# A four-layer attention block on one core: the value bias of self attention is loaded earlier, and filler matmuls are added to the first layer's attention

**Profiler page.** One profiled execution on the slowest core, in us unless ns is written; L12 is line 12 of the kernel. 1 busy time (PEld: TensorE's weight loads), 2 busy tenths in 40 slices (PEclk: granted clock), 3 DMA queues, 4 the chain that ended last, 5 costly groups with the idle time before them and its releaser, 6 DMA issues. The chain is left out here.

```text
span 4046.2 us, 85569 instructions
## 1 busy us (share of the span) xinstructions
PE 3643.4 (90%) x35190; PEld 1247.7 (31%) x35252; DVE 3396.8 (84%) x3314; ACT 2799.8 (69%) x4037; POOL 229.6 (6%) x196
## 2 busy tenths in 40 slices
PE   6796899999999969999999998599869999999997
PEld 2363222222222232222222222255422222222222
DVE  4434999999999659999999995599879999999981
ACT  0441588888888816888888886255418888888885
POOL 3000000000000000000000000244300000000000
PEclk9657799999999968999999999699859999999998
DMA  3103012111111311011011012400011101111100
GB/s 106 50 2 57 22 29 30 17 28 30 19 26 18 68 40 30 16 30 30 16 30 30 16 18 62 80 6 5 3 39 28 30 16 30 30 21 25 30 3 9
DMA packets 60005, 118.34 MB, mean 29 GB/s; under 512 B 11618, under 2 KB 51746, under 8 KB 54370
## 3 DMA queue, kind: packets, MB, share of 16 engines
q1 hardware_dynamic: 56196, 110.19, 14.9%
q10 hardware_dynamic: 3456, 3.15, 0.3%
HBM read 84.95 MB, written 28.26 MB: 28 GB/s over the span
## 5 line engine op out<-in xcount | busy, mean ns | idle before, releaser
L1859 DVE TENSOR_REDUCE chunk_max<-max_scores 128x2 f32<-128x988 f32 (+1 forms) x2496 | 2787.0, 1177 | 122.0 <-PE max_scores L1707 82.9
L1838 ACT ACTIVATE probs<-scores 128x512 f32<-128x512 f32 (+1 forms) x3231 | 2453.2, 808 | 459.1 <-PE scores L1733 434.2
L1760 PE MATMUL values_sum<-probs,values 128*9 128x256 f32 x19584 | 1367.7, 382 | 0.0
L1733 PE MATMUL scores<-queries,key_ring 49*128 49x512 bf16 x4800 | 1226.6, 384 | 44.5 <-ACT probs L1838 12.1
L1707 PE MATMUL max_scores<-key_ring,queries 48*128 48x494 bf16 (+1 forms) x4992 | 979.7, 391 | 161.0 <-DVE chunk_max L1859 105.5
L1760 PEld LDWEIGHTS values_sum<-probs,values 128*9 128x9 f32 x19584 | 374.7, 89 | 758.0 <-issue 570.4
L1707 PEld LDWEIGHTS max_scores<-key_ring,queries 48*128 48x128 bf16 x4992 | 240.4, 94 | 853.0 <-DVE chunk_max L1859 528.9
L1733 PEld LDWEIGHTS scores<-queries,key_ring 49*128 49x128 bf16 x4800 | 305.2, 94 | 636.3 <-ACT probs L1838 546.3
L1392 ACT ACTIVATE probs<-scores 128x512 f32<-128x512 f32 x256 | 138.5, 592 | 106.0 <-PE scores L1344 106.0
L1811 ACT ACTIVATE values<-scores 128x512 f32<-128x512 f32 (+2 forms) x45 | 25.1, 565 | 209.3 <-PE scores L1717 195.6
L1418 DVE TENSOR_REDUCE chunk_max<-max_scores 128x1024 f32 (+1 forms) x128 | 154.9, 1213 | 8.8 <-PE max_scores L1300 8.7
(11 more groups left out here) (205 smaller groups left out, 1637.4 us busy)
## 6 DMA issues: line engine op xcount, KB each, us to landing
key_ring<-k_parts SPq DMA_DIRECT2D x96, 300.2 KB
key_ring<-k_parts SPq DMA_DIRECT2D x96, 200.1 KB
key_ring<-k_parts SPq DMA_DIRECT2D x96, 100.1 KB
k_parts<-queries SPq DMA_DIRECT2D x72, 128.0 KB, 2.4
o_whole<-values_sum_s SPq DMA_DIRECT2D x45, 128.0 KB, 8.0
queries<-q_rows SPq DMA_DIRECT2D x8, 672.0 KB, 9.5
k_parts<-k_part SPq DMA_DIRECT2D x36, 128.0 KB, 2.4
context<-in_ctx_t SPq DMA_DIRECT2D x1, 3202.0 KB, 17.2
```

Source lines behind the costliest of these rows:

```text
L1733: return pe.matmul(sc[:, g % 3, :], keys(rows, h, P * t, P * (t + 1)), qb[rows, q], start=True, stop=True)
L1760: mm = pe.matmul(acc[32 * b:32 * b + WV, 0:QBLOCK], vb[rows, h, t, :], pr[rows, slot, QBLOCK * (b % 2):QBLOCK * (b % 2 + 1)], start=(t == ...
L1838: act.activation(pr[:, a % RING:a % RING + b - a, :], sc[:, a % 3:a % 3 + b - a, :], ACT.Exp)\
L1859: dve.tensor_reduce(mx[:, h % 2, c, :, j], mxb[:, w % 2, :, 0:width], AX.X, ALU.max)\
```

**Starting point.**

- median of 3 runs: 4050.84 us (4049.95 to 4052.11)
- profiled execution: 4047.96 us, span of its instructions 4046.2 us
- mean granted clock of TensorE: 0.927
- PE busy: 3643.4 us, 90% of the span
- DVE, ACT, POOL busy: 3396.8 us (84%), 2799.8 us (69%), 229.6 us (6%)

**Computes.**

```python
scores = jnp.einsum('bhid,bhjd->bhij', q, kf) * DH ** (-0.5)
probs = jax.nn.softmax(jnp.where(mask[None, None], scores, -1e+30), axis=-1)
o = jnp.einsum('bhij,bhjd->bhid', probs, vf)
...
V = (v_in @ wv + bv).reshape(Bq, Tk, NUM_HEADS, HEAD_DIM)
```

**Patch.** Two edits. In `turn` of the first layer's attention, after its waits and before its transposes, PE does eight matmuls with the bf16 identity as stationary and `mean_w` read as bf16 (128 x 256) as moving operand. They write columns of `pt_own` that the transposes then overwrite; nothing reads their result.

In self attention the value bias is loaded once (128 x 128 f32), in SP's list of `query_terms`, ahead of its waits, into the first 128 columns of `o_raw`. `key_value_terms` no longer loads it, and its add reads the same 128 columns for all four tiles. The semaphore is one that outlives the phase.

```diff
@@ windowed_attention, turn
                     pe.wait_ge(turned_copied, 2 * n)
+                for _ in range(8):
+                    pe.matmul(pt_own[:, 0:2 * P], k.ident_b[:], k.mean_w[:].bitcast(BF16), start=True, stop=True)
                 for t in range(4):
@@ query_terms (new argument early=())
         def _(sp):
+            for name, dst, src in early:
+                sp.dma_start(dst, src).then_inc(k.arrived[name], 16)
             for p, ready in enumerate((high, middle, low)):
@@ key_value_terms (argument vbias in place of bv_row)
-        vbias = sb("v_bias", [P, TPI, C])
-        bias_loaded = sem("bias_loaded")
@@ SP
-            if bv_row is not None:
-                for t in range(TPI):
-                    sp.dma_start(vbias[:, t, :], bv_row.partition_broadcast(P)).then_inc(bias_loaded, 16)
+            sp.wait_ge(k.arrived["v_bias"], 16)
@@ DVE
-                dve.wait_ge(bias_loaded, 16 * TPI)
+            dve.wait_ge(k.arrived["v_bias"], 16)
-                dve.tensor_tensor(vf[0:tk, b, :], vps[b][0:tk, :], vbias[0:tk].rearrange("p t n -> p (t n)"), ALU.add)\
+                dve.tensor_tensor(vf[0:tk, b, :].rearrange("p (t n) -> p t n", t=TPI),
+                                  vps[b][0:tk, :].rearrange("p (t n) -> p t n", t=TPI), vbias[0:tk, :].unsqueeze(1).to_broadcast([tk, TPI, C]), ALU.add)\
@@ program
+            vbias = o_raw[:, 0:C]
+            k.arrived["v_bias"] = k.ctx.enter_context(k.nc.semaphore("arrived_v_bias"))
-            query_terms(k, hn, k.w["L3_xattn_sa_wq"], v["L3_xattn_sa_bq"], q_rows, qb, k.self_rows, whole=True)
+            query_terms(k, hn, k.w["L3_xattn_sa_wq"], v["L3_xattn_sa_bq"], q_rows, qb, k.self_rows, whole=True,
+                        early=[("v_bias", vbias, d["bv_sa"].partition_broadcast(P))])
-                            d["bv_sa"], k_self, vb)
+                            vbias, k_self, vb)
```

More of the change, by code:

```diff
@@ L972, in gated_ffn, with query_terms @@
                                                       in1=cols(k.x, n), op0=ALU.add, op1=ALU.add))
-def query_terms(k, src, w, bias, q_rows, rows_of, rest_fetched, whole=False):
+def query_terms(k, src, w, bias, q_rows, rows_of, rest_fetched, whole=False, early=()):
     nc = k.nc
@@ L1057, in load_query_rows, with key_value_terms @@
                         q_rows[half, :, lo:hi].rearrange("r h n -> r (h n)"))
-def key_value_terms(k, src, tk, ni, wk, bk, wv, bv_row, k_parts, vb):
+def key_value_terms(k, src, tk, ni, wk, bk, wv, vbias, k_parts, vb):
     nc = k.nc
```

**Predicted.** PE at its lower clock was taken to bound the first layer's attention, DMA of `v_bias` self attention's start. Profiled 4047.96 us - 12 (filler) - 7.5 (bias) = 4028.5, plus 2.9 for the median: 4031; 8 in 10 from 4010 to 4072.

**After the run.** Run time stayed within half a per cent, down by 0.27%.

| | before | after |
|---|---|---|
| median (lowest to highest, runs) | 4047.45 us (4033.4 to 4052.11, 11) | 4034.96 us (4027.22 to 4039.59, 11) |
| ratio, 95% interval | | 0.9973 [0.9964, 0.9982] |
| profiled execution | 4047.96 us | 4035.97 us |
| mean granted clock | 0.927 | 0.937 |

The change makes the kernel faster by 0.27%, some 11 us. The forecast was 4031, with 4010 to 4072 around it. By the two traces the whole gain is 12.0 us, and both places that the prediction priced have moved. But one of its terms is off by 7 us: 19.5 us were forecast, and 11 to 12 came. That the time is only 4 us from the forecast is partly luck. The forecast started from 4050.84, a median of 3 runs, and the 11 runs above put the kernel before at 4047.45, 3.4 us lower.

What follows compares the result with a forecast made beforehand.

Steps and rivals of the forecast that it cites:

- Swings, from the filler: First layer's attention: filler lifts the clock, which falls again each step; 60% of time at the upper clock, six steps -11 us.
- the prediction's formula: Attention step at mixed clocks: 1 / (0.6/11.9 + 0.4/19.35) = 14.1 us, against 15.93 before.
- the copies' chain: Attention: masking, maxima, exponentials and ACT's copy of the turned tile, 6.9 us after the scores, not shortening with the clock.
- the other half step: Attention at the upper clock: `values` 1.1, filler 0.86, `turn` 0.95, `scores` 2.0, in all 4.9 us.
- The tail: Last four half steps of the first layer's attention: some -1 us in the sum.
- a warm tail: Last four half steps at the upper clock: 4.1 us each instead of 5.26, with the last values some -4.5.
- cold filler: Last four turns at the lower clock: one filler hidden by a 2.79 us wait, three cost 1.71 each, 5.1 us.
- The bias: Self attention's start: the early bias load moves the chain of adds from 2582.05 to 2574.5; -7.5 us, bounds -4 and -8.5.
- what is late next: Self attention after the bias edit: last `k_self` store, ACT's and POOL's value pieces, query rows; all before the new end.
- The rival that the bias was hidden anyway: Rival 4, self attention: query rows land later than thought; 3 to 4 us less gained; no chance of its own.
- The first rival: Attention's clock stays at 0.50, transposes and tiled `values` not counting; filler only cost, +18.1 in all, 4069 us; chance 0.36.
- The third: Attention's clock rises early and stays up, also over the wait for the copies: -30 - 7.5, 4013 us; chance 0.17.

**Why the prediction was right and wrong.**

**Swings, from the filler: right in kind.** With the filler the clock rose; each edit alone showed that it is the filler, and it fell again in each step as foreseen. The half steps ranged from 5.5 to 7.8 us; none was at the 9.7 that the prediction expected between the fast ones. In the steady part -11 us was forecast and -11.6 came. That agreement has two errors in it which cancel. The share of time at the upper level was taken as 60% and was 71% over the same six steps. The step at the upper level was taken as 11.9 us and is 12.41 where it is seen undisturbed (the kernel with the wait filled). By the prediction's formula these two give 13.9 us a step, and 14.0 were measured. Of the 12.41, the copies' chain is as priced (229.46 - 222.58 = 6.88 us, forecast 6.9), the other half step is 222.58 - 217.05 = 5.53 us and not 4.9. The term mis-sized in it is `scores`, half of 3.94 = 2.0 by the prediction and 227.40 - 224.93 = 2.47 by the trace: its rows don't halve with the clock. For the same reason PE's wait is 1.27 us, where 1.9 was forecast.

**The tail: wrong.** The sum gave the last four half steps -1 us, from a warm tail of -4.5 and a cold one of +5.1 by the same clock share as in the steady part. They came to +5.8. The prediction had seen the wait for the copies that opens the tail, but not drawn the conclusion that it drops the clock just there: at 276.1 us it is down, and the three turns that follow, each with a wait of 1.17 us, never lift it. The 5.1 of cold filler was right, and confirmed by the kernel without filler in the tail, -4.9; the step that failed was to use one mean share for two stretches with different waits. The other 0.9 us of the 5.8 are the opening wait, which grew from 2.79 to 3.74 since PE reaches it sooner. Together they took half of the filler's gain. A rise in the tail is not impossible, as two of the other kernels had one; the sum had no term for either case.

**The bias: right in place, smaller in size.** The chain of adds did move by 7.5 us: from the memset to the add 10.87 us before, 2572.84 - 2569.47 = 3.37 after. But `any_key` gained 6.4 of them: the idle time ahead of it grew from 4.34 to 5.48 us. The view of waits of SP from 2570 to 2586 us after (who waits, for whom, total, times, longest in us) and the landing times of the key stores say why:

```profile
SPq L1108 <- DMA k_self<-k_part: 2.6, 1, 2.6
```

```profile
L1109 SPq DMA_DIRECT2D k_self<-k_part x6: 538/544/567, 2572.5 to 2580.7; - x6
...
DMA to landing us min/median/max: 2.3/3.0/6.8
```

Line 1108 is SP's wait, ahead of a store of the second batch, for the store of the same part of the first batch. That first store goes out at 2572.49 beside the query rows and takes 6.8 us, to 2579.3. Only then does SP issue the second batch's three stores, one behind the other from 2579.39, and the last of them goes out at 2580.7, 1.25 us after its piece was ready (2577.88 + 1.57 = 2579.45). Before, the first store took even longer, 8.1 us from 2574.13, but it was done at 2582.2, ahead of DVE's second batch, and the last store left at 2588.7 with its piece (2588.66). With the bias alone the wait is 3.6 us and the idle time 6.54: both one more. So 1.1 us were lost where the sum had 0, through a wait in SP's list that the prediction had not listed among what is late next. That the first store is slow because it shares the transfers with the query rows, as the prediction named, fits the times, but no run moved the rows or took that wait away. From the first `v_product` to `any_key` 13.0 us were forecast, and 2584.93 - 2570.81 = 14.12 measured. The rival that the bias was hidden anyway would have left 3.5 to 4.5 us of gain; the traces have 6.4, and 5.3 with the bias alone, and the query rows landed 9.8 us after their issue, not later than before.

**The reason for the rise: only partly right.** The prediction took a dense row of `values`, filler and `turn` as the cause and bf16 matmuls as its core. That the place of the filler matters is borne out by the filler among the scores, which did far less. That `values` must be part of the row is refuted by the first rise, which came before the first `values` in six kernels of seven. That the core must be bf16 matmuls is refuted by the transposes, and four fillers did at least as well as eight. The first rival, no rise at all, did not come, and its reason about transposes didn't hold here. The third, that the clock stays up, isn't what this change does, but is what happens once the wait is filled too.

What stays open: when a rise comes in the tail (it did with transposes and with four fillers, one profiled run each, and not in the two traces with eight), whether filler holds the clock by its own work or by shortening the wait, and whether the kernel before has the rise by itself in some executions. Its 73 runs reach from 4028.94 us at a mean clock of 0.936 to 4053.57 at 0.926; the profiled one, at 0.927, has no rise, and the quickest ones left no trace.

**What to carry to other kernels.**

Where the profile shows TensorE fully busy at a granted clock of 0.50, a little filler next to its densest work can be worth more than it costs: at best it took 121.8 us of attention to 98.3 here. Then look for the wait that appears once the clock is up and put filler ahead of that too, since the clock falls there. Price filler stretch by stretch: where a long wait has dropped the clock and only short work follows, as in a pipeline's last turns, filler pays only if a rise still comes. A small load that a phase needs early belongs ahead of the large one on its queue, but look for the waits between stores in the issuing engine's list that the large one will now reach.

**What the runs showed of the hardware.**

- 122 us of attention with PE busy for 112 of them stayed at 1.2 GHz, and eight fillers of 0.21 us in a step (the kernel with the first turn's alone), in the right place, took it to 2.4 GHz for about half of the attention. Being busy by the profile's count is thus not what lifts it.
- Eight more f32 transposes in each turn lifted the clock as eight bf16 matmuls did, though first after 11.9 us and not after 4.3.
- An unfilled wait of 1.27 us in a step of 14.0, behind thin scores, was enough for swings; with matmuls in it and 0.27 us left the clock held for 75 us. With matmuls in it and 1.10 us left it held behind six of eight waits.
- When the clock rises in a short phase differs from one execution to the next. Two kernels with the same work up to that point had it 4.6 and 15.3 us after the first filler. Places without any edit moved by 2 to 4 us between two traces, and the runs of the kernel before lie 25 us apart, the quicker ones at the higher mean clock. Gains below that need medians of many runs; a sum of two traces is for finding the place.
